# Second sums in two tables by pairs of groups, first edges counted in phase a, and idle products written into other banks

**Profile.** One profiled execution on the slowest core, in us unless ns is written; L12 is line 12 of the kernel. 1 busy time (PEld: TensorE's weight loads), 2 busy tenths in 40 slices (PEclk: granted clock), 3 DMA queues, 4 the chain that ended last, 5 costly groups with the idle time before them and its releaser, 6 DMA issues.

```text
span 3286.8 us, 66420 instructions
## 1 busy us (share of the span) xinstructions
PE 2714.4 (83%) x14900; PEld 2159.0 (66%) x14900; DVE 2165.9 (66%) x8892; ACT 859.7 (26%) x2460; POOL 2094.3 (64%) x1674
## 2 busy tenths in 40 slices
PE   6877777777777598999888788888888888886998
PEld 5666666666665476666666577787888787884443
DVE  6777777777777765555555366555655555555998
ACT  3444444444444200000000000000000000002999
POOL 7776666667667088888888745555555555555443
PEclk8666666666666699999999887777666777766999
DMA  6666566556555377777777666666666666664887
GB/s 190 172 169 169 163 166 163 157 163 173 161 163 162 108 116 123 122 123 123 123 123 122 111 154 140 144 137 136 144 142 136 135 139 141 140 136 122 297 298 255
DMA packets 595192, 506.48 MB, mean 154 GB/s; under 512 B 373873, under 2 KB 425329, under 8 KB 595138
## 3 DMA queue, kind: packets, MB, share of 16 engines
q1 hardware_dynamic: 364946, 364.14, 39.0%
q0 software_dynamic: 137632, 51.35, 17.4%
q10 hardware_dynamic: 92560, 90.42, 8.9%
HBM read 324.96 MB, written 180.67 MB: 154 GB/s over the span
## 4 chain that ended last, share of the span: by engine, by line
DMA 21%; PE 20%; DVE 16%; POOL 16%; issue 13%; SPq 8%; ACT 5%; DVEq 1%; ACTq 1%; POOLq 0%
DMA ax<-sums,addi_b 14%; POOL ax L519 14%; PE pQ L1150 8%; DMA packed<-early 7%; DVE early L852 3%; ACT early L590 3%; POOL axe L519 2%; DVE late L826 2%; DVE place_lo L882 2%; PE pX L1301 1%; DVE place_hi L881 1%; SPq L312 1%; SPq L369 1%; PE pQ L1299 1%; PE pX L1302 1%
## 5 line engine op out<-in xcount | busy, mean ns | idle before, releaser
L512 POOL DMA_INDIRECT early<-in_x,gidx x782 | 744.8, 952 | 320.1 <-issue 224.5
L519 POOL DMA_INDIRECT ax<-sums,addi_b x391 | 610.0, 1560 | 512.8 <-ACT sums L650 379.8
L519 POOL DMA_INDIRECT axe<-sums,addi_a x391 | 612.2, 1566 | 204.2 <-issue 190.9
L650 ACT ACTIVATE sums<-pD 128x256 f32<-128x256 f32 x196 | 75.1, 383 | 1517.5 <-DMA ax<-sums,addi_b 791.9
L1219 PE MATMUL pB<-ident,middle 128*64 128x128 f32 x1568 | 318.9, 389 | 27.1 <-DMA middle<-axe 27.1
L1032 DVE COPY_PREDICATED eb<-em,pX 128x256 f32<-128x256 int32 x98 | 43.2, 441 | 414.3 <-ACT em L685 414.3
L1219 PEld LDWEIGHTS pB<-ident,middle 128*64 128x64 f32 x1568 | 289.1, 208 | 37.6 <-issue 27.3
L1139 PE MATMUL pD<-wnode,late 65*128 65x64 f32 x1568 | 294.1, 369 | 19.1 <-DMA late<-in_xt 19.0
L1139 PEld LDWEIGHTS pD<-wnode,late 65*128 65x128 f32 x1568 | 293.8, 288 | 22.4 <-issue 19.3
L1241 PE MATMUL pD<-vals,early 128*128 128x64 f32 x1960 | 272.1, 301 | 31.6 <-DVE vals L989 31.6
L1241 PEld LDWEIGHTS pD<-vals,early 128*128 128x128 f32 x1960 | 258.9, 214 | 55.9 <-issue 55.9
(11 more groups left out here) (172 smaller groups left out, 5426.9 us busy)
## 6 DMA issues: line engine op xcount, KB each, us to landing
srow<-in_src_row SPq DMA_DIRECT2D x294, 256.0 KB
late<-in_xt SPq DMA_DIRECT2D x98, 256.0 KB
hd<-late SPq DMA_DIRECT2D x98, 256.0 KB
ax<-zero ACTq DMA_DIRECT2D x98, 256.0 KB
keep<-nf_row SPq DMA_DIRECT2D x196, 128.0 KB
eb<-hd SPq DMA_DIRECT2D x98, 256.0 KB, 3.4
middle<-axe SPq DMA_DIRECT2D x196, 128.0 KB, 3.1
hd<-eb SPq DMA_DIRECT2D x98, 256.0 KB
```

Source lines behind the costliest of these rows:

```text
L512: nc.gpsimd.indirect_dma_start(rows[:, r, g % G, half_row:half_row + D], None, x, at(gidx[:, b * 2 * G + g:b * 2 * G + g + 1])).then_inc(p ...
L519: nc.gpsimd.indirect_dma_start(table_, at(addi[ph][:, col:col + 1]), sums[:, b % 2, g, :], None, compute_op=ALU.add).then_inc(into, 16)
```

**Old kernel.**

- median of 3 runs: 3283.35 us (3282.83 to 3285.98)
- profiled execution: 3288.6 us, of which the span of its instructions is 3286.8 us
- PE: 2714.4 us busy (83% of the span), 14900 products
- DVE: 2165.9 us (66%)
- POOL: 2094.3 us (64%)
- ACT: 859.7 us (26%)
- DMA: 506.48 MB, mean 154 GB/s

**Reference program.**

```python
# layer 1: the largest message per target, plus a linear term
msg = relu(concat([x[dst], x[src] - x[dst]]) @ W_edge + b_edge)
agg = segment_max(msg, dst);  agg = where(isfinite(agg), agg, 0)
x = layernorm(x + agg + x @ W_res + b_res)
# layer 2: two weighted sums over the edges
alph = clip(sigmoid(alpha_train), 1e-7, 1 - 1e-7)
ax = segment_sum(edge_weight[:, None] * x[dst], src)        # first sum
ax = alph * segment_sum(edge_weight[:, None] * ax[dst], src)  # second sum
x = layernorm(x + clip(nan_to_num(ax - x), -10, 10))
```

**Change tried.**

1. `ax2` becomes two tables, `ax20` for groups 0 and 1 and `ax21` for groups 2 and 3, with a semaphore each. Phase b compares and merges over pairs as phase a does: 6 products for 10, comparisons of 128, 256, 128, 256 columns for 128, 256, 384, 512. POOL waits before groups 0 and 2 for the adds of the batch before into the table in question.
2. Both tables are zeroed in phase one (one more block per step), and in the end both are read: SP loads a third block, `fb`, and POOL adds `fa + fb` before it subtracts.
3. `places` and `histogram` move from phase one into `spots` and `pack` of phase a; the counts add up in the PSUM bank `half(pX, 1)` over all batches, and `counts` is gone. `start_of` is made after phase a's last batch, and SP's two transfers of it stand after the last `put`, ahead of the loads for phase b.
4. The idle products of phase a go into `half(pX, 0)`, which `back` writes next, and into the `half(pB, q)` that was just read out. Phase b has none, before and now.

```diff
-        ax2, hd = table("ax2", NT, D), table("hd", NPAD, D)
+        ax2, hd = [table(f"ax2{t}", NT, D) for t in range(T)], table("hd", NPAD, D)
...
-        pHist = pQ[0:HI, 2 * (BLK + 1):2 * (BLK + 1) + LO + 1]
+        pHist = half(pX, 1)[0:HI, 0:LO + 1]
...
@@ SP, after the last put
+            sp.wait_ge(u_made, 1)
+            sp.dma_start(starts_row.rearrange("o (h l) -> (o h) l", h=HI), start_of[:, :]).then_inc(u_moved, 16)
+            sp.wait_ge(u_moved, 16)
+            sp.dma_start(starts[:, :], starts_row).then_inc(u_moved, 16)
...
@@ SP, load (the end)
-                sp.dma_start(fa[:, r, :], block_of(ax2, b)).then_inc(f_in[r], 16)
+                sp.dma_start(fa[:, r, :], block_of(ax2[0], b)).then_inc(f_in[r], 16)
+                sp.dma_start(fb[:, r, :], block_of(ax2[1], b)).then_inc(f_in[r], 16)
...
@@ POOL
-                after(pool, b_sc, 64 * b)
                 for g in range(G if b < NB - 1 else G - 1):
-                    add("b", b, g, ax2, b_sc)
+                    if g % T == 0:
+                        after(pool, b_sc[g // T], 32 * b)
+                    add("b", b, g, ax2[g // T], b_sc[g // T])
 
             def difference(b, r, k):
-                pool.wait_ge(f_in[r], 32 * (k + 1))
+                pool.wait_ge(f_in[r], 48 * (k + 1))
+                nc.gpsimd.tensor_tensor(fa[:, r, :], fa[:, r, :], fb[:, r, :], ALU.add).then_inc(f_both, 1)
+                pool.wait_ge(f_both, done(b))
                 after(pool, f_clip, done(b - 2))
                 nc.gpsimd.tensor_tensor(fv[:, r % 2, :], fa[:, r, :], fh[:, r, :], ALU.subtract).then_inc(f_diff, 1)
...
@@ ACT, zeros
-                act.dma_start(block_of(ax2, b), zero[:, 0:CH * D]).then_inc(tables_zeroed, 16)
+                for t in range(T):
+                    act.dma_start(block_of(ax2[t], b), zero[:, 0:CH * D]).then_inc(tables_zeroed, 16)
...
@@ DVE, spots (phase a)
+                    for g in range(G):
+                        v.tensor_scalar(place_hi[:, q, g, :], upward[:, 0:HI], hi[:, ds(b * G + g, 1)], None, ALU.is_equal)
+                        v.tensor_scalar(place_lo[:, q, g, :], upward[:, 0:LO + 1], lo[:, ds(b * G + g, 1)], None, ALU.is_gt)
...
@@ DVE, after phase a's last batch
+                    dve.wait_ge(c_mm, NB)
+                    ch.link(v.tensor_copy(edges_in[:, :], pHist))
+                    v.tensor_scalar(minus[:, :], edges_in[:, LO:LO + 1], -1.0, None, ALU.mult).then_inc(c_minus, 1)
+                    dve.wait_ge(u_below, 1)
+                    ch.link(v.tensor_copy(before_hi[:, :], pBefore))
+                    v.tensor_scalar(start_of[:, :], edges_in[:, 0:LO], before_hi[:, 0:1], None, ALU.add).then_inc(u_made, 1)
...
@@ PE, merge and pack
-                        js = range(i, (i // T + 1) * T) if ph == "a" else range(i, G)
+                        js = range(i, (i // T + 1) * T)
...
+                    for g in range(G):
+                        nc.tensor.matmul(pHist, place_hi[:, q, g, :], place_lo[:, q, g, :], start=(whole and b == 0 and g == 0),
+                                         stop=(whole and b == NB - 1 and g == G - 1))
...
@@ PE, second_pass
-                            keep_busy(4)
+                            keep_busy(half(pX, 0), 4)
                     back(b, r, k)
-                    if ph == "a":
-                        keep_busy(4)
+                    keep_busy(half(pB, r % 2), 4 if ph == "a" else 0)
```

More of the change, by code:

```diff
@@ L209, in program @@
         hring = sb("hring", [P, RING, G * D])
-        carve, again = arena("late", 10300)
+        carve, again = arena("late", 11600)
         xn = carve(D + 1, RING, 2 * EB)
@@ L220, in program @@
         again()
-        fh, fa, fo = (carve(P, RING, CH * D) for _ in range(3))
+        fh, fa, fb, fo = (carve(P, RING, CH * D) for _ in range(4))
         fv, fpos, fneg = (carve(P, 2, CH * D) for _ in range(3))
@@ L644, in sums_out @@
                     if not (isinstance(b, int) and b < 2):
[L645 to L649 removed]
+                        for t in range(T):
+                            act.wait_ge((a_sc if ph == "a" else b_sc)[t], 32 * (b - 1))
                     nc.scalar.activation(sums[:, q, :, :].rearrange("p g d -> p (g d)"), half(pD, q)[:, 0:G * D],
@@ L875, in norm @@
                                 count[:, q, :].rearrange("p (h g) -> p h g", h=2), base, ALU.add).then_inc(p1_found, 1)
-            def places(b, r):
-                q = r % 2
-                after(dve, p1_srch, done(b - 2))
-                for g in range(G):
-                    v.tensor_scalar(place_hi[:, q, g, :], upward[:, 0:HI], hi[:, ds(b * G + g, 1)], None, ALU.is_equal)
-                    ins = v.tensor_scalar(place_lo[:, q, g, :], upward[:, 0:LO + 1], lo[:, ds(b * G + g, 1)], None, ALU.is_gt)
-                ins.then_inc(h_where, 1)
-            def counts(b):
-                after(dve, p1_found, done(b - 1))
-                v.tensor_tensor(edges_in[:, :], edges_in[:, :], pHist, ALU.add)
             def variance_of(b, r):
@@ L939, in _ @@
             dve.wait_ge(p1_found, NB)
-            v.tensor_scalar(minus[:, :], edges_in[:, LO:LO + 1], -1.0, None, ALU.mult).then_inc(c_minus, 1)
             ch.mark(v.tensor_scalar(dn[:, :], scol[:, :], 7, CH - 1, ALU.logical_shift_right, ALU.bitwise_and))
@@ L966, in _ @@
             ch.link(v.tensor_tensor(slot[:, :], isfirst[:, :], pIncl, ALU.mult))
-            v.memset(origin[:, :], -1.0 * P).then_inc(u_made, 1)
-            dve.wait_ge(u_made, 1)
-            v.tensor_scalar(start_of[:, :], edges_in[:, 0:LO], before_hi[:, 0:1], None, ALU.add).then_inc(u_made, 1)
+            ch.link(v.memset(origin[:, :], -1.0 * P))
             ch.link(v.tensor_tensor_scan(origin[:, :], origin[:, :], zero[:, 0:NB * CH], 1.0 * P, ALU.add, ALU.add))
@@ L1152, in find @@
                 ins.then_inc(p1_srch, 1)
-            def histogram(b, r):
-                q = r % 2
-                hold(h_where, done(b))
-                hold(p1_found, done(b - 1))
-                for g in range(G):
-                    nc.tensor.matmul(pHist, place_hi[:, q, g, :], place_lo[:, q, g, :], start=(g == 0), stop=(g == G - 1))
             def messages(b, r, k):
@@ L1288, in _ @@
                     pack(*last_step)
+                    hold(c_minus, 1)
+                    nc.tensor.matmul(pBefore, upto[0:HI, 0:HI], edges_in[:, LO:LO + 1], start=True, stop=False)
+                    nc.tensor.matmul(pBefore, upto[0:HI, EB - P:EB - P + HI], minus[:, :], start=False, stop=True).then_inc(u_below, 1)
                 else:
```

58 lines of the change are left out of this document (22 added, 36 removed).

**After the run.** Change in run time: -10.0%.

The changed kernel takes 2960.79 us, the median of 9 runs (2939.93 to 2972.59); the kernel before, run beside it, 3284.66 us (10 runs, 3278.93 to 3292.73). The ratio is 0.9002, with a 95% interval of 0.8978 to 0.9026. The forecast was 2940 us with a range of 2860 to 3070: the time lies in the range, 21 us above the forecast. The profiled execution took 2956.58 us, its span 2954.8.

What follows compares the result with a forecast made beforehand. Limits taken: wait loops in phase one and phase b, POOL in phase a, busy PE, DVE and ACT in the end. 3288.6 - 118 + 3 + 1 - 315 + 87 = 2946.6, less 5.25: 2940 us, range 2860 to 3070.

Steps and rivals of the forecast that it cites:

- Phase one: Search and counting stage: without counting in its loop, POOL's gathers become the limit; last `tot` at 1008, -118 us.
- Phase a: First adding phase: POOL is the limit, DVE and PE have room for the moved counting; +3 us, between 0 and 26.
- PE over 92% busy: Sign for phase a: after the change PE over 92% busy there, at 7.5 us a batch.
- Before phase b: Between phases a and b: SP's extra round trip for `start_of` just fits its idle time; +1 us, between 0 and 5.
- Phase b: Second adding phase: two tables remove the wait for the landing; 8.0 us a batch instead of 11.23, -315 us.
- The rival of late landings: Phase b: closer batches make adds land later; no gain at 9 us, 3438 us in all at 10.5; chance 0.04.
- The end: Last stage: POOL's second operation and DVE's clips take turns; 3.53 us a block instead of 2.65, +87 us.
- its sign: Sign for the last stage: DVE clips of 1.2 to 1.5 us; clips of 0.42 would make the step wrong.
- The figure for DMA at full share: Last stage, if DMA at full share were the limit: 3.11 us a block, about +45 us.
- phase one's bound without the allowance of 10 us: Search and counting stage: -125 us if the 10 us added for unevenness are left out.
- a loop of 1.86 + landing + 0.78: Phase b, loop of one table: nothing gained with a landing of 9 us, kernel slower from 9.3 us on.

Runs made afterwards that it cites:

- run 2: Kernel before with only the counting moved into phase a and the idle products in other banks, one second table kept: 3202.59 us, ratio 0.9728.
- run 7: The change with the second table `ax21` declared after all other tables: 2926.63 us, ratio 0.8855.
- run 10: Kernel before with its one second table declared with twice the rows, upper half never touched: 3389.74 us, ratio 1.0258.
- run 3: The change, but the first add of a batch in phase b waits for both tables: 3360.83 us, ratio 1.0190.
- run 4: The change without POOL's sum of `fa` and `fb` in the end, both still loaded: 2918.21 us, ratio 0.8848.
- 11: The change with `ax21` declared between `hrow` and `packed`: 2983.75 us, ratio 0.9025.

**Why the prediction was right or wrong.**

**Phase one** held in mechanism: with the counting gone POOL's gathers are the limit, without a wait but their 0.30 us gaps, and run 2 shows that the counting alone does it. The size was 8 us off. The last gather started at 993.2 instead of 976: 782 gathers averaged 0.960 us, and the prediction took the median of the earlier trace rows, 0.944, in a group whose longest is 1.29. The tail behind the gathers was shorter than allowed, 22.8 us for 32. The zeroing writes cost nothing that shows, since run 2, with half of them, ends phase one at 1019.2 and the change at 1016.0.

**Phase a is the step that failed**: "+3 us, between 0 and 26 if PE's gaps cannot take it", measured +29.5, outside its own bounds. Two things were wrong in it. It read POOL as the limit from the pace alone, 7.53 beside 7.46, and did not read the chain there, which names SP's stores in the kernel before already (1160 to 1750 us, by line):

```profile
by line: DMA packed<-early 35.9%; issue 17.0%; SPq L312 7.3%; SPq L369 7.0%; SPq L378 6.8%; SPq L342 6.7%; SPq L309 5.9%; SPq L345 5.2%; SPq L285 1.5%; PE pX L1268 1.2%; SPq L284 0.7%; SPq L370 0.5%; PE pD L1241 0.5%; PE pB L1215 0.4%; PE p
```

And it priced what the diff moves in time, not what it moves in memory. The moved work itself cost what the step says: 7.57 us a batch with it in run 2, 7.59 in run 7. The rest, 0.25 us a batch, goes away when the table is declared last (run 7), and 0.22 of it comes without any of the change (run 10). PE over 92% busy was foreseen, and it is 91% (182.05 of 200).

**Before phase b** the round trip of SP fitted, +1.9 for +1.

**Phase b** held: the wait went, POOL is near its own pace, PE's clock rose to 0.82 and its idle share fell from 14 to 8%; 7.87 us a batch for 8.0. The forecast took the middle between POOL's 7.46 and DMA's 8.2 at a share of 0.88; DMA went to 0.94, and PE's products took 459.83 / 3052 = 0.151 us each for the 0.175 of before, and no wait of POOL's is put down to PE. What holds a batch above POOL's pace is mostly the landing of adds; the step gives that loop 7.7 us and did not count it among what is late next. The rival of late landings was half there: landings did grow to 6.5 us in places, but most of the growth came with the table's place (5.87 at most from 2000 to 2500 us in run 7, 5.45 before), and the split wait hides most of it. Had the wait stayed, that growth would have made the whole change slower, 1.019 in run 3.

**The end** came out near its term, 3.39 us a block for 3.53 and +73.4 us for +87, by the cycle that the step adds up: subtraction, sum, two clips. But its sign was wrong, and clips of 0.42 us were what the prediction had named as proof against this step: clips of 1.2 to 1.5 us were to show, and their median is 414 ns. It had the wrong instruction waiting: it is the `shift` ahead of the clips that is held until POOL's sum is through, so that the clips find POOL done. The cycle is shorter than added up because neighbours on an engine overlap: in the block shown it is 1.22 us from the subtraction's start to the sum's, 1.22 from there to the first clip, 0.33 to the second and 0.56 to the next subtraction, 3.33 in all. The figure for DMA at full share, 3.11 us, was too high: run 4 moved 364 GB/s at 2.86 us a block.

**The total** is partly luck: phase a's 26.5 us above its term are made up for by phase b's 12.6 and the end's 13.6 below theirs. Two figures of the prediction do not follow from its own terms, though neither enters the sum: phase one's bound without the allowance of 10 us is -128, not -125; and with a loop of 1.86 + landing + 0.78 phase b gains nothing from a landing of 8.6 us on, and the kernel is slower from 8.9, not 9 and 9.3.

**What to carry to other kernels.**

Read the chain of waits in every stage that a change touches, also where a pace agrees with an engine's: here SP's row of stores was the loop of phase a within 1% of POOL's. When a change adds a table in device memory, try it behind the others too; declaring 25.8 MB of unused room ahead of the old tables cost this kernel 2.6% with no change in its work. And a wait that is split hides the landing behind it, so compare with and without the split at the same places.

**What was not expected of the hardware.**

The order and room in which tables are declared changes how long transfers take to land: without and with the unused room (run 10), stores into `packed` were waited for 2.33 and 2.72 us a batch (154.0 / 66 and 171.5 / 63), and adds of 128 rows in phase b, into a table that nothing was put ahead of, took 4.8 and 5.7 us (medians in the chain). That it is the place in memory is the reading that fits runs 7, 10 and 11; the addresses are not in the trace, so it stays open what in the place does it.

The DMA engines kept a mean share of 0.94 for 500 us of phase b, where 7.87 us a batch still lay within 0.41 of POOL's own pace, and moved 364 GB/s in a stretch of large ones (run 4, 2660 to 2860 us), where the kernel before moved 298.
